# Softmax additions split by head group between GpSimd and VectorE, with later rope pieces and first maxima

## The edit

VectorE does the 40 additions of groups 0 and 4 and GpSimd the 60 of groups 1 to 3; where the engine changes, the first addition waits for the last of the other. On VectorE an addition stands ahead of `normalise` and of the step's pieces. In groups 1 to 3 the next group's rope and stacked pieces come one to three steps later, and its first maxima two steps later (the `stacked_then` table and `16 + i` serve groups 1 to 3; group 0 has tables of its own, which stay).

```diff
+def adds_on_vector(g):
+    return g in (0, NG - 1)
...
-    stacked_then = (("rl", 0, 3), ("rh", 0, 5), ("n0", 0, 8), ("n1", 0, 12),
-                    ("rl", 1, 20), ("rh", 1, 22), ("n0", 1, 24), ("n1", 1, 29))
+    stacked_then = (("rl", 0, 6), ("rh", 0, 8), ("n0", 0, 11), ("n1", 0, 14),
+                    ("rl", 1, 22), ("rh", 1, 24), ("n0", 1, 26), ("n1", 1, 31))
...
-                put(g * NU + (16 + i if g else m_first[i]), "m", g + 1, i)
+                put(g * NU + (18 + i if g else m_first[i]), "m", g + 1, i)
...
 # GpSimd
+                if g == 1 and u == ADDS[0]:
+                    pool.wait_ge(add_done, number)
...
-                if 0 <= s < NALL and s % NU in ADDS:
+                if 0 <= s < NALL and s % NU in ADDS and not adds_on_vector(s // NU):
                     add_up(*divmod(s, NU))
...
 # VectorE
+            def add_up(g, u):
+                qt, kt = UNITS[u]
+                number = (g + 1) * len(ADDS) + ADDS.index(u)
+                dve.wait_ge(exp_done, NS + g * NU + u + 1)
+                if g == NG - 1 and u == ADDS[0]:
+                    dve.wait_ge(add_done, number)
+                if kt == 1:
+                    dve.wait_ge(sum_done, g * NA + ADDED_TILES.index(qt) + NA - 1)
+                    sofar = probs[:, (g * NU + u - 1) % NP_, :]
+                else:
+                    dve.wait_ge(add_done, number)
+                    sofar = added[:, qt % 2, :]
+                V.tensor_tensor(added[:, qt % 2, :], sofar, probs[:, (g * NU + u) % NP_, :], ALU.add).then_inc(add_done, 1)
...
                 if 0 <= s < NALL:
+                    if u in ADDS and adds_on_vector(g):
+                        add_up(g, u)
                     if u in LAST:
                         normalise(g, LAST.index(u))
```

## The program it belongs to

```python
h = _layernorm(x) * (1 + ca) + sa
q_c = _rmsnorm(h @ w_q_a, g_q_a)
q = (q_c @ w_q_b).reshape(B, S, 20, 256).transpose(0, 2, 1, 3)
q_nope, q_rope = (q[..., :192], q[..., 192:])
ckv = h @ w_kv_a
k_latent, k_rope = (ckv[..., :64], ckv[..., 64:])
kv = (_rmsnorm(k_latent, g_kv_a) @ w_kv_b)        # per head: 192 of k_nope, 32 of v
q_rope = q_rope * cos + _rotate_half(q_rope) * sin
k_rope = k_rope * cos + _rotate_half(k_rope) * sin
scores = jnp.einsum('bhqd,bhkd->bhqk', q, k) * scale
scores = jnp.where(causal, scores, jnp.finfo(scores.dtype).min)
attn = jax.nn.softmax(scores, axis=-1)
out = jnp.einsum('bhqk,bhkd->bhqd', attn, v)
x = x + ga * (out @ w_o)
h = _layernorm(x) * (1 + cb) + sb
x = x + gb * ffn(h)                               # fp8 quantised linear layer
```

## The kernel as it stood

| | before |
|---|---|
| median of 3 runs, us | 445.69 (443.68 to 446.08) |
| profiled execution: time / span, us | 448.18 / 446.4 |
| mean granted TensorE clock, share of full | 0.962 |
| TensorE busy, us (share of span) | 386.6 (87%) |
| VectorE busy | 296.9 (67%) |
| ScalarE busy | 252.5 (57%) |
| GpSimd busy | 221.7 (50%) |
| GpSimd's additions, L607 | 100 of about 1.285 us |
| VectorE subtraction L1364, same shape, out of SBUF | 2 of 0.69 us |
| VectorE addition L1516, same shape, beside GpSimd's at the end | 2 of 1.26 us |
| VectorE L1393, second normalisation, 128x256 | 8, from 0.40 to 1.48 us |
| TensorE's wait for L607 in group 4; for L1393 | 4.2; 2.8 |
| VectorE's wait at L1452 for the queries' transfers | 3.0 |
| chain that ended last | TensorE 60%, VectorE 15%, GpSimd 9%, ScalarE 6% |

### Its profile

One profiled execution on the slowest core, in us unless ns is written; L12 is line 12 of the kernel. 1 busy time (PEld: TensorE's weight loads), 2 busy tenths in 40 slices (PEclk: granted clock), 3 DMA queues, 4 the chain that ended last, 5 costly groups with the idle time before them and its releaser, 6 DMA issues.

```text
span 446.4 us, 9521 instructions
## 1 busy us (share of the span) xinstructions
PE 386.6 (87%) x3458; PEld 284.5 (64%) x3458; DVE 296.9 (67%) x752; ACT 252.5 (57%) x559; POOL 221.7 (50%) x193
## 2 busy tenths in 40 slices
PE   3988998999998989898999898999897999979613
PEld 3865775767776756666776676777665777656401
DVE  4577765766567867665867665867764578644567
ACT  1355343535554578794488794489792246658150
POOL 2255147246680399792285671285671134456502
PEclk9998989999999999999999999999999799999955
DMA  8990000024144044043034044034045000000002
GB/s 250 243 318 5 1 0 3 1 47 104 40 97 96 0 96 95 3 104 87 0 93 100 1 95 95 0 91 101 4 106 152 25 2 1 1 1 1 1 0 94
DMA packets 18016, 28.56 MB, mean 64 GB/s; under 512 B 3761, under 2 KB 7442, under 8 KB 17970
## 3 DMA queue, kind: packets, MB, share of 16 engines
q1 hardware_dynamic: 17538, 27.37, 24.3%
q10 hardware_dynamic: 432, 0.59, 0.4%
HBM read 10.12 MB, written 1.05 MB: 25 GB/s over the span
## 4 chain that ended last, share of the span: by engine, by line
PE 60%; DVE 15%; POOL 9%; ACT 6%; issue 5%; SPq 3%; DMA 1%; POOLq 0%; DVEq 0%; ACTq 0%
PE ps L986 9%; PE ps L1120 7%; PE ps L1087 7%; PE ps L1089 6%; PE ps L1092 6%; POOL added L607 5%; PE ps L997 4%; PE ps L1130 3%; PE ps L1095 3%; POOL q_full L582 2%; DVE rec L1435 2%; SPq L479 2%; ACT shift L770 2%; PE ps L943 2%; DVE row_part L1375 2%
## 5 line engine op out<-in xcount | busy, mean ns | idle before, releaser
L810 ACT ACTIVATE probs<-ps 128x512 f32<-128x512 f32 x180 | 105.7, 591 | 142.4 <-PE ps L1095 75.0
L607 POOL TENSOR_TENSOR added<-added,probs 128x512 f32<-128x512 f32 x70 | 89.9, 1285 | 21.6 <-ACT probs L810 13.3
L986 PE MATMUL ps<-k_hi,q_hi 128*128 128x512 f32 (+2 forms) x240 | 81.7, 394 | 9.3 <-DVE row_part L1375 7.3
L1372 DVE CUSTOM_DVE_ANT_0 ps<-ps,mask 128x128 f32<-128x128 f32 (+3 forms) x160 | 77.0, 500 | 13.9 <-PE ps L986 12.4
L1087 PE MATMUL ps<-q_hi,k_hi 128*128 128x512 f32 x180 | 78.9, 438 | 1.0 <-ACT ps L802 0.7
L1435 DVE RECIPROCAL rec<-ps 128x128 f32<-128x128 f32 x40 | 38.2, 956 | 56.3 <-PE ps L1130 56.3
L1089 PE MATMUL ps<-q_lo,k_hi 128*128 128x512 f32 x180 | 71.8, 399 | 0.0
L1092 PE MATMUL ps<-q_hi,k_lo 128*128 128x512 f32 x180 | 71.8, 399 | 0.0
L1375 DVE TENSOR_REDUCE row_part<-ps 128x1 f32<-128x512 f32 x80 | 54.8, 684 | 20.0 <-PE ps L986 20.0
L802 ACT ACTIVATE ps<-shift 128x512 f32<-128x512 f32 x104 | 60.8, 595 | 2.9 <-ACT shift L788 0.4
L986 PEld LDWEIGHTS ps<-k_hi,q_hi 128*128 128x128 f32 x240 | 43.2, 190 | 29.4 <-DVE row_part L1375 9.8
(11 more groups left out here) (176 smaller groups left out, 563.7 us busy)
## 6 DMA issues: line engine op xcount, KB each, us to landing
q_hi<-swapped SPq DMA_DIRECT2D x32, 128.0 KB, 2.3
q_lo<-swapped SPq DMA_DIRECT2D x32, 128.0 KB, 2.4
q_hi<-q_full SPq DMA_DIRECT2D x64, 64.0 KB, 2.0
q_lo<-q_full SPq DMA_DIRECT2D x64, 64.0 KB, 2.0
wqT<-in_wqT_dram SPq DMA_DIRECT2D x5, 288.0 KB, 13.8
x<-in_x_dram SPq DMA_DIRECT2D x2, 512.0 KB, 5.4
x<-in_x_dram SPq DMA_DIRECT2D x1, 1024.0 KB, 5.2
out_dram<-oT SPq DMA_DIRECT2D x4, 256.0 KB, 2.3
```

Source lines behind the costliest of these rows:

```text
L607: nc.gpsimd.tensor_tensor(added[:, qt % 2, :], sofar, probs[:, (g * NU + u) % NP_, :], ALU.add).then_inc(add_done, 1)
L810: nc.scalar.activation(probs[:, n % NP_, :], score_bank(u), ACT.Exp, scale=SCALE).then_inc(exp_done, 1)
L986: return nc.tensor.matmul(b[:, 0:wide], q_hi[g % 2][:, j, qt * P:(qt + 1) * P], k_hi[:, k0:k0 + wide], start=True, stop=True)
L1372: last = V.tensor_tensor_reduce(b[:, 0:w], b[:, 0:w], mask[:, CH - w:], 1.0, LOWEST, ALU.add, ALU.max, accum_out=dst)
```

## Expected

The prediction took TensorE to bound most of the kernel. Its terms, 3.7 - 1.5 - 4.2 + 2 + 2, summed to +2.0 us, so 447.7 us, range 441 to 454, with chances 0.27 faster, 0.28 same, 0.45 slower.

## Timing with the edit

Faster: a run takes 1.1% less time than it did.

| | before | after |
|---|---|---|
| median, us (16 runs each) | 447.76 (443.60 to 451.82) | 442.08 (438.65 to 444.24) |
| ratio of times | | 0.9891, 95% interval 0.9863 to 0.9920 |
| profiled execution: time / span, us | 448.18 / 446.4 | 441.33 / 439.3 |
| VectorE busy, us | 296.9 | 319.9 |
| GpSimd busy, us | 221.7 | 174.7 |

The account below looks back on a forecast made before the run.

Parts of the forecast that it names:

- the failed step: Group 4: 4.2 us won from TensorE's waits for additions, against 2 us lost as additions load an already busy VectorE.
- +2 us: Group 0: 14 us more on VectorE, in order behind maxima, while TensorE has no slack, costs 2 us.
- -1.5 us: Groups 1 to 3: later first combination wins 2.5 us of TensorE's waits; second, ahead of tile 6's last addition, loses 1.0.
- +3.7 us: Boundary before group 4: ScalarE's rounding, tied to the rope step moved from 22 to 24, comes later, costing 3.7 us.
- two steps of 1.86 us: Boundary before group 4: the rope step's move from 22 to 24, at 67/36 us a step, makes +3.7 us.
- The strongest way to the other side: VectorE absorbs all 40 additions idle; TensorE's waits for GpSimd (7.8 us) and L1393 (2.8) vanish, against 3.7 at the boundary: 438.8 us.

## Afterwards

### Why the prediction was wrong

The forecast was 2.0 us slower; the kernel became about 4.9 us faster. **The main cause is group 4: with its additions on VectorE, tiles 3 to 7 take 44.1 us instead of 49.4.** Done alone, that part took 443.31 us against 445.93 (ratio 0.9925, 95% 0.9869 to 0.9981), and the same 44.1 us. The four kernels that left group 4 as it was took 49.4 to 49.6 us for these tiles. The rest of the change brings no gain of its own that can be told: all the later pieces alone gave 1.0029, group 0's additions alone 1.0019. In whole times the three parts add up to only 1.2 us faster (-3.3, +1.3 and +0.8, each good to about 2 us or more), so it is the stretches of the traces, and not that sum, that assign the gain.

Point by point:

- **Group 4, the failed step.** The forecast put 4.2 us of gain (TensorE's waits for the additions) against 2 us of loss, since VectorE was already 24.1 of 30 us busy in one early part of the group (363 to 393 us). The loss did not come. VectorE rose to 26.8 of 28 us in the matching part, but TensorE, the engine that sets the pace, was 27.7 of 28 busy. Where the forecast had the loss, there was half the gain: tile 2 to tile 3 took 0.2 us more, tile 3 to tile 5 took 21.8 us instead of 24.4, and tile 5 to tile 7 22.3 instead of 25.0. Here an engine close to full cost nothing, as TensorE's matmuls no longer waited for additions in group 4. The gain was larger as well, 5.3 us in all instead of a net 2.2; what makes it larger than the 4.2 us of waits is not shown.
- **Why group 4 gained.** The forecast counted an addition's time (1.285 against 0.69 us) and hardly the order of GpSimd's queue. In group 4 GpSimd also takes a power of the variance that VectorE makes from the output projection. Additions whose probabilities were ready stood behind that wait, for tile 7 until 414.5 us with the first operand there at 410.65, and then ran one after another until 418.7. A kernel that left every addition on GpSimd at 1.29 us, and only let them pass the power by two steps, took 44.5 us for tiles 3 to 7 and 443.52 us against 445.93. A kernel with the short additions on VectorE that had to wait for the power again took 46.7 us and a ratio of 0.9996. So wait and additions form one chain. Fewer additions behind the wait took TensorE off it; shorter ones behind the same wait did half of that by the trace (TensorE waited 1.3 us for them, against 4.2 before). After the change the chain there is TensorE's own.
- **Group 0: +2 us was forecast, 0 to 1 came.** Fourteen microseconds more on VectorE raised it from 57.0 to 71.4 of 89 us in the kernel with only this part, with the stretch 0.9 to 1.2 us longer; in the whole change the stretch was 0.1 us longer than before.
- **Groups 1 to 3: -1.5 us was forecast, -1.2 came, and that is luck.** Both parts were larger than thought: moving the first half's pieces and the maxima alone gained 3.6 us there (forecast: 2.5), and moving the second half's pieces as well gave back 2.5 in the change (forecast: 1.0). Nor is the cause the forecast one. It took the gain out of TensorE's waits for the additions, but in these groups they were 3.6 us before, 3.5 with the first half and the maxima late, and 3.9 in the change. The gain stands early in a group (tiles 0 to 3 of groups 2 and 3 took 18.3 us each instead of 20.2). With the first half late TensorE's wait for ScalarE's shift by the row maxima fell from 4.4 to 0.3 us in these groups and other waits grew; which of them carries the gain was not tested.
- **The boundary before group 4: +3.7 us was forecast, +1.6 came** beside the kernel before, and up to +3.5 beside the other kernels with the old steps. VectorE's wait for the last transfer grew from 3.0 to 4.7 us, the direction that the forecast had. What it missed is that the move of the first half and the maxima acts at the same place: alone it shortened the wait to 1.4 us and the boundary by 4.1. With the second half put back, the change's boundary was 5.4 us shorter and the kernel took 436.77 us against 445.04 (0.9785, where the change had 0.9891). Of those 5.4 us, 3.1 lie between tile 7 of group 3 and tile 0 of group 4, near the forecast's "two steps of 1.86 us", and 2.3 between tiles 0 and 2, where the clocks differ. Steps counted at an even pace do not give the time of ScalarE's rounding: the one that opens the transfers lay at 325.39 us before, 325.85 with all pieces late and 320.10 with the first half late. Why the later first half brings the rounding forward by 5.3 us while tile 7 of group 3 comes only 3.5 earlier was not tested.
- **The clock's part was not in the forecast.** Over the 10 us behind VectorE's wait at the boundary the granted clock was 0.66 in four kernels (waits of 2.8 to 4.7 us), 0.83 in three (2.4 to 2.7 us) and 1.00 in two (1.4 and 1.6 us). The same work, tile 0 to tile 2 of group 4, took 15.4 to 15.8 us in the first four, 14.6 in the three and 13.3 in the two. So of the 4.1 us by which the late first half shortens the boundary, 2.5 lie where the clock stayed full; no run changes the clock alone. Kernels with the old steps ranged from 30.3 to 32.2 us at the boundary, 1.2 of it in this same stretch, so single figures are good to about 2 us.

The strongest way to the other side that the forecast named, 438.8 us, had TensorE's waits for GpSimd and for the second normalisation both vanish. The direction was right; the waits for additions fell from 7.8 to 3.9 us, all of it in group 4, and those for the normalisation from 2.8 to 2.6.

The terms as the traces give them, +0.1 for group 0, -1.2, +1.6 and -5.3, sum to -4.8 us. That this meets the timed -4.9 so closely is in part luck, with single traces good to about 2 us at the boundary.

### What to carry to other kernels

Before pricing an operation that moves to another engine, read what stands ahead of it in the queue it leaves: an operation whose operands are ready but which sits behind a wait for a third engine can cost the whole wait, and reordering the queue may bring nearly as much as the faster engine (4.9 of 5.3 us here). Judge the new engine not by its busy share but by whether the pacing engine begins to wait for it. And test the parts of a schedule change apart: here one half of the piece moves was worth about 1.6% alone and the other half gave it back, which the sum of the two, 1.0029, hid. The whole change without that other half was 2.2% faster than the kernel before, twice the gain of the change.

### What the hardware showed that was not expected

- VectorE's normalisation L1393 (128x256, one tensor operand in SBUF) took 0.40 to 1.48 us before; the one that began at 414.48 us, beside a GpSimd addition from 414.52 to 415.81, took 1.48. In the change, with no additions on GpSimd in group 4, all eight took 0.40 to 0.41 us. The Trainium skill, in "SBUF — State Buffer", section "Who interferes with whom", says that a VectorE `tensor_scalar` in a 2-port mode and a GpSimd instruction exclude each other on a shared port pair; the trace agrees, in that all five normalisations that overlapped an addition ended 0.15 us behind it; the mode is in no row. The section also says that whoever issues first gets the pair; by the recorded starts the normalisation at 414.48 us began 0.04 us ahead of the addition and was still the one that waited.
- The interference also runs the other way: beside VectorE's additions GpSimd's power of one column took 0.77 us on average in the change (0.88 to 0.95 in the five slowed ones) instead of 0.55.
- A wait of 3 us ahead of dependent matmuls was followed by a slow stretch: the granted clock was 0.59 and 0.72 in the two 5 us slices behind it before (and 0.50, the lower of its two levels, 1.2 GHz, from 345 to 350 us), and 1.00 in both where the wait was 1.4 us.
